# Key rows stored by pair, and the placing product of a recurrence as two wide matmuls over masked values

## The edit

Key rows lie in HBM by pair of batch and half first and by step second, so that a chunk of one pair is one run of 16 x 32 x 4 = 2048 bytes, where a whole chunk was one run of 8192 bytes; the tile that takes them has the same order. The masks are built so that the keys are masked by the position within a pair (`own_first`) and the values by half (`own_half`), where before the keys alone were masked four ways. The placing product is one matmul of 128 columns for each 64 partitions, where it was two of 64 columns. The value parts are read by VectorE and no longer by TensorE, so their tile comes free earlier, and the load of values is issued one chunk earlier, with that of the keys.

```diff
-                        sp.dma_start(kr_d[:, m * P:(m + 1) * P, b * HH + h, :].rearrange("j t n -> t j n"),
+                        sp.dma_start(kr_d[:, b * HH + h, m * P:(m + 1) * P, :].rearrange("j t n -> t j n"),
...
+                nc.vector.tensor_reduce(out=own_half[:, :], in_=own_rows[:, :].rearrange("p (h e) -> p h e", e=TWO), op=ALU.add, axis=AXX)
+                nc.vector.tensor_reduce(out=own_first[:, :], in_=own_rows[:, :].rearrange("p (h e) -> p e h", e=TWO), op=ALU.add, axis=AXX)
...
-        k_row = sb("rc_k_row", [P, 2, TC, PAIRS, RN])
+        k_row = sb("rc_k_row", [P, 2, PAIRS, TC, RN])
...
-        k_blk = sb("rc_k_blk", [P, 2, TC, B, HH * TWO, RN], BF16)
+        k_blk = sb("rc_k_blk", [P, 2, TC, B, TWO, RN], BF16)
+        v_blk = sb("rc_v_blk", [P, 2, TC, B, HH, RV], BF16)
...
-                eng.dma_start(k_row[RN * j:RN * (j + 1), c % 2, :, :, :].rearrange("p t x n -> p (t x n)"),
-                              bc(kr_d[j, c * TC:(c + 1) * TC].rearrange("t x n -> (t x n)").unsqueeze(0), RN, TC * PAIRS * RN)).then_inc(row_in[c % 2], 16)
+                eng.dma_start(k_row[RN * j:RN * (j + 1), c % 2, :, :, :].rearrange("p x t n -> p x (t n)"),
+                              bc(kr_d[j, :, c * TC:(c + 1) * TC, :].rearrange("x t n -> x (t n)").unsqueeze(0), RN, PAIRS, TC * RN)).then_inc(row_in[c % 2], 16)
...
-                    eng.wait_ge(arg_ps[i], (c - 1) * TC + FIRST + i)
+                    eng.wait_ge(arg_ps[0], (c - 2) * TC + FIRST + i)
...
-                if 0 < c < CHUNKS - 1:
-
-                    for b in range(B):
-                        sp.wait_ge(arg_ps[b], last_step(c - 1))
-                    load_values(sp, c + 1, paced=True)
                 if c + 2 < CHUNKS:
                     sp.wait_ge(blk_ready, prepared(c))
+                    load_values(sp, c + 2, paced=True)
                     load_keys(sp, c + 2, paced=True)
...
-                nc.vector.tensor_tensor(lean[:, at, :, :], lean[:, at, :, :], k_row[:, s, at, :, :],
+                nc.vector.tensor_tensor(lean[:, at, :, :], lean[:, at, :, :], k_row[:, s, :, at, :].rearrange("p x t n -> p t x n"),
                                         ALU.subtract).then_inc(lean_ready, 1)
...
-                for r in range(HH * TWO):
-                    last = nc.vector.tensor_scalar(k_blk[:, s, at, :, r, :], k_lean[:, s, at, :, :], own_rows[:, r:r + 1], None, ALU.mult)
+                for e in range(TWO):
+                    nc.vector.tensor_scalar(k_blk[:, s, at, :, e, :], k_lean[:, s, at, :, :], own_first[:, e:e + 1], None, ALU.mult)
+                dve.wait_ge(values_in[s], (c // 2 + 1) * VALUES_LD)
+                for h in range(HH):
+                    last = nc.vector.tensor_scalar(v_blk[:, s, at, :, h, :], v_lean[:, s, at, :, :], own_half[:, h:h + 1], None, ALU.mult)
                 last.then_inc(blk_ready, 1)
...
-                if t % TC == 0 and b == 0:
-                    pe.wait_ge(values_in[c % 2], (c // 2 + 1) * VALUES_LD)
...
-                for h in range(HH):
-                    for i in range(P // HALF):
-                        at = slice(HALF * i, HALF * (i + 1))
-                        nc.tensor.matmul(ps[at, 2 * b + t % 2, h * RV:(h + 1) * RV],
-                                         k_blk[at, c % 2, t % TC, b, TWO * h:TWO * (h + 1), :].rearrange("r e n -> r (e n)"),
-                                         v_lean[at, c % 2, t % TC, b, :], start=(h == 0), stop=False, skip_group_check=True)
+                for i in range(P // HALF):
+                    at = slice(HALF * i, HALF * (i + 1))
+                    nc.tensor.matmul(ps[at, 2 * b + t % 2, 0:HH * RV].rearrange("p (h v) -> p h v", v=RV),
+                                     k_blk[at, c % 2, t % TC, b, :, :].rearrange("r e n -> r (e n)"),
+                                     v_blk[at, c % 2, t % TC, b, :, :], start=True, stop=False, skip_group_check=True)
```

More of the change, by code:

```diff
@@ L1156, in recurrence_masks @@
     sb, _ = alloc(nc, ctx, "rcm_")
-    return {"same4": sb("same4", [P, J, RN]), "row_heads": sb("row_heads", [P, P // J, HH * TWO]),
+    return {"same4": sb("same4", [P, J, RN]), "row_heads": sb("row_heads", [P, P // J, HH * TWO]), "own_half": sb("own_half", [P, HH]), "own_first": sb("own_first", [P, TWO]),
             "same_n": sb("same_n", [P, RN]), "own": sb("own", [P, J]), "own_two": sb("own_two", [P, TWO]),
@@ L1180, in projections @@
         w_qk, wv, c_qk, cv, wa, a_log, dt_b = (w[n] for n in ("w_qk", "wv", "c_qk", "cv", "wa", "a_log", "dt_b"))
-        same4, row_heads, same_n, own, own_two, own_rows = (
-            masks[n] for n in ("same4", "row_heads", "same_n", "own", "own_two", "own_rows"))
+        same4, row_heads, same_n, own, own_two, own_rows, own_half, own_first = (
+            masks[n] for n in ("same4", "row_heads", "same_n", "own", "own_two", "own_rows", "own_half", "own_first"))
         wa_rep, a_exp = sb("pr_wa_rep", [P, HH, J, RN]), sb("pr_a_exp", [P, HH])
@@ L1490, in place_masks @@
                 nc.vector.tensor_reduce(out=same_n[:, :], in_=same4[:, :, :].rearrange("p j n -> p n j"), op=ALU.add, axis=AXX)
-                nc.vector.tensor_reduce(out=own_rows[:, :], in_=row_heads[:, :, :].rearrange("p r j -> p j r"), op=ALU.add, axis=AXX)
+                link(nc.vector.tensor_reduce(out=own_rows[:, :], in_=row_heads[:, :, :].rearrange("p r j -> p j r"), op=ALU.add, axis=AXX))
+                nc.vector.tensor_reduce(out=own_half[:, :], in_=own_rows[:, :].rearrange("p (h e) -> p h e", e=TWO), op=ALU.add, axis=AXX)
+                nc.vector.tensor_reduce(out=own_first[:, :], in_=own_rows[:, :].rearrange("p (h e) -> p e h", e=TWO), op=ALU.add, axis=AXX)
                 link(nc.vector.tensor_reduce(out=own[:, :], in_=same4[:, :, :], op=ALU.add, axis=AXX))
@@ L1645, in recurrence @@
         sq_out = sb("rc_sq_out", [P, 2, TC // TWO, HH, RV])
-        same_n, own, own_two, own_rows = (masks[n] for n in ("same_n", "own", "own_two", "own_rows"))
+        same_n, own, own_two, own_half, own_first = (masks[n] for n in ("same_n", "own", "own_two", "own_half", "own_first"))
         ps = ctx.enter_context(nc.psum_tensor("rc_ps", [P, 8, 512], F32))
@@ L1773, in less_rank_one @@
                     dve.wait_ge(row_in[s], (c // 2 + 1) * ROW_LD)
-                nc.vector.tensor_tensor(k_row[:, s, at, :, :], k_row[:, s, at, :, :],
-                                        bc(kcol[:, :, :, now].rearrange("p b h t -> p t (b h)").unsqueeze(3), P, n, PAIRS, RN),
+                nc.vector.tensor_tensor(k_row[:, s, :, at, :], k_row[:, s, :, at, :],
+                                        bc(kcol[:, :, :, now].rearrange("p b h t -> p (b h) t").unsqueeze(3), P, PAIRS, n, RN),
                                         ALU.mult).then_inc(rank_ready, 1)
                 dve.wait_ge(rank_ready, done)
-                nc.vector.tensor_tensor(lean[:, at, :, :], lean[:, at, :, :], k_row[:, s, at, :, :],
+                nc.vector.tensor_tensor(lean[:, at, :, :], lean[:, at, :, :], k_row[:, s, :, at, :].rearrange("p x t n -> p t x n"),
                                         ALU.subtract).then_inc(lean_ready, 1)
@@ L2102, in hybrid @@
     out_stored = nc.alloc_semaphore("out_stored")
-    kr_d = scratch("kr_d", [J, T, PAIRS, RN])
+    kr_d = scratch("kr_d", [J, PAIRS, T, RN])
     kp_d = scratch("kp_d", [TWO, PARTS, HH * TWO, T, B, RN], BF16)
```

## The computation

```python
def step(S, inp):
    k_t, v_t, q_t, d_t = inp
    kn = k_t / (jnp.linalg.norm(k_t, axis=-1, keepdims=True) + EPS_NORM)
    qn = q_t / (jnp.linalg.norm(q_t, axis=-1, keepdims=True) + EPS_NORM)
    retrieved = jnp.einsum('bhnv,bhn->bhv', S, kn)
    delta = v_t - retrieved
    S = jnp.tanh(d_t[..., None, None] * S + kn[..., None] * delta[..., None, :])
    Sq = jnp.einsum('bhnv,bhn->bhv', S, qn)
    out = Sq * (Sq * jax.nn.sigmoid(Sq))
    return (S, out)
```

## Where the time went without the edit

| what | value |
|---|---|
| median of three runs | 1206.66 us |
| the profiled execution | 1206.87 us, span 1204.8 us on its slowest core |
| spans of the 8 cores | 1194.4 to 1204.8 us |
| TensorE busy, instructions | 914.2 us (76%), 15494 matmuls |
| VectorE, ScalarE busy | 755.1 us (63%), 542.9 us (45%) |
| advance (L1874), matmuls | 8192 records, 412.5 us busy, 228 ns each |
| place (L1864), matmuls | 4096, 256.4 us busy, 192 ns each |
| look-up (L1891), matmuls | 2048 records, 108.5 us busy, 276 ns each |
| tanh (L1848) | 1024, 284.4 us busy, 278 ns each |
| key rows, transfers | 128 of 256 KB |
| instruction packets | 127, 2.08 MB |

### Its profile

How to read it: one execution, slowest core, us unless ns; L and a number is a source line. 1 busy time by engine, 2 the same in 40 slices (tenths; PEclk the granted TensorE clock), 3 DMA queues, 4 the chain that set the end, 5 groups by cost and what they waited for, 6 DMA issues and landing times. The chain is left out here.

```text
span 1204.8 us, 39360 instructions; the slowest of 8 cores (1194.4 to 1204.8 us)
## 1 busy us (share of the span) xinstructions
PE 914.2 (76%) x15494; PEld 632.9 (53%) x15494; DVE 755.1 (63%) x961; ACT 542.9 (45%) x1527; POOL 256.6 (21%) x193
## 2 busy tenths in 40 slices
PE   6586676865782378989888898888888889567775
PEld 2132234632331157777776677676777767245642
DVE  2899962783766376765766667567676671434783
ACT  3775502244556024444444454444444445741244
POOL 5457742564433000000000000000000000122560
PEclk9699897796886689999999999999999999677776
DMA  3000001000029942432333433334344321100000
GB/s 84 1 0 1 1 14 57 1 1 1 1 34 110 115 111 75 98 106 72 99 96 86 108 87 95 97 86 102 86 97 100 85 66 26 23 1 1 1 1 17
DMA packets 89014, 67.46 MB, mean 56 GB/s; under 512 B 73729, under 2 KB 78466, under 8 KB 84610
## 3 DMA queue, kind: packets, MB, share of 16 engines
q1 hardware_dynamic: 82490, 63.72, 24.2%
q10 hardware_dynamic: 6344, 1.23, 0.9%
HBM read 54.44 MB, written 10.49 MB: 54 GB/s over the span
## 5 line engine op out<-in xcount | busy, mean ns | idle before, releaser
L1874 PE MATMUL rc_ps<-rc_state,rc_step_m 64*64 64x64 f32 x8192 | 412.5, 228 | 56.4 <-issue 20.5
L1848 ACT ACTIVATE rc_state<-rc_ps 128x128 f32<-128x128 f32 x1024 | 284.4, 278 | 323.9 <-PE rc_ps L1874 303.4
L1874 PEld LDWEIGHTS rc_ps<-rc_state,rc_step_m 64*64 64x64 f32 x8192 | 340.1, 135 | 139.3 <-issue 137.1
L1864 PE MATMUL rc_ps<-rcp_v_lean,rc_k_blk 64*64 64x64 bf16 x4096 | 256.4, 192 | 18.2 <-issue 9.6
L1864 PEld LDWEIGHTS rc_ps<-rcp_v_lean,rc_k_blk 64*64 64x64 bf16 x4096 | 196.1, 109 | 20.1 <-issue 19.5
L1815 DVE COPY rc_sq_out<-rc_ps 128x512 f32<-128x512 f32 x64 | 44.2, 691 | 203.4 <-PE rc_ps L1891 203.4
L1952 POOL TENSOR_TENSOR po_y<-po_o,po_rms 128x512 f32<-128x512 f32 x4 | 6.3, 1564 | 675.1 <-DVE po_rms L2044 675.1
L1891 PE MATMUL rc_ps<-rc_state,rc_q_blk 128*8 128x128 f32 x2048 | 108.5, 276 | 5.4 <-issue 4.9
L1011 PE MATMUL f_ps<-f_qk,ident 128*128 128x256 f32 x256 | 76.5, 470 | 24.2 <-DVE f_qk L874 24.2
L277 POOL TENSOR_TENSOR ss_prod<-ss_state,ss_c_all 128x512 f32<-128x512 f32 x64 | 80.1, 1279 | 39.1 <-ACT ss_c_all L302 22.1
L715 POOL TENSOR_TENSOR f_pv<-f_s,f_v 128x2048 f32<-128x2048 f32 x16 | 71.9, 4500 | 70.0 <-ACT f_s L769 70.0
(11 more groups left out here) (257 smaller groups left out, 1014.3 us busy)
## 6 DMA issues: line engine op xcount, KB each, us to landing
rc_k_row<-kr_d SPq DMA_DIRECT2D x128, 256.0 KB, 4.0
rcp_v_lean<-vp_d SPq DMA_DIRECT2D x62, 144.0 KB
rcp_k_lean<-kp_d SPq DMA_DIRECT2D x186, 24.0 KB
sq_d<-rc_sq_out SPq DMA_DIRECT2D x128, 32.0 KB
vp_d<-pr_v_parts SPq DMA_DIRECT2D x6, 384.0 KB, 5.0
by_token<-sq_d SPq DMA_DIRECT2D x32, 64.0 KB, 4.0
kp_d<-pr_k_parts SPq DMA_DIRECT2D x8, 192.0 KB, 8.2
prw_cv<-in_L_attn_b_v_conv_w SPq DMA_DIRECT2D x1, 1024.0 KB, 5.5
```

Source lines behind the costliest of these rows:

```text
L1848: act.activation(state[:, b, (t + 1) % RING, :, :], ps[:, 2 * b + t % 2, 0:HH * RV].rearrange("p (h v) -> p h v", v=RV), ACT.Tanh).then_in ...
L1864: nc.tensor.matmul(ps[at, 2 * b + t % 2, h * RV:(h + 1) * RV], k_blk[at, c % 2, t % TC, b, TWO * h:TWO * (h + 1), :].rearrange("r e n -> r ...
L1874: last = nc.tensor.matmul(ps[at, 2 * b + t % 2, h * RV:(h + 1) * RV], step_m[at, c % 2, t % TC, b * HH + h, :, :].rearrange("p e n -> p (e ...
```

## On the chip

The edit cost 4.4% of the run time.

The kernel became slower: 1262.86 us median (1251.74 to 1271.94) against 1206.09 us, a ratio of 1.044 with a 95% interval of 1.037 to 1.052. The forecast was 1179 us. The profiled execution took 1261.24 us, with spans of 1236.8 to 1259.1 us on the eight cores. In some executions the cores of one die run at a lower granted clock and take some per cent longer; ratios and their intervals leave these out.

A forecast was written before the change was run, and what follows sets the result against it. The prediction took the recurrence's 512 dependent steps as the bound, with TensorE stalling for instructions. Gains of 9, 13 and 8 us against a cost of 2 us made 28 us less: 1179 us, between 1155 and 1202 us.

The forecast's parts named there:

- the term for the packets: Recurrence: remaining stalls, 54 us, shortened by about a quarter as packets before a fetch go from 8 KB to 2 KB: 13 us.
- The way to the other side: Four times as many row packets delay fetches 0.2 us on about 100 stalls, placing gains nothing: about 1220 us; slower 0.08.
- The reading of the stalls: Recurrence: 0.124 us a step, 63 us over 512 steps, is TensorE waiting for its instructions behind the row transfers.
- fewer instructions: Recurrence: four placing matmuls and four weight loads fewer a step, a seventh fewer TensorE instructions and stalls: 9 us.
- the look-up steps: Every second step, where TensorE's queue sets the pace by 0.13 us: two wider placings give back perhaps 0.03 us, 8 us.
- The added work on VectorE: Recurrence: two products of 2048 elements in place of two of 1024, 1 us a chunk, hidden in VectorE's idle time.
- The head of the recurrence: Start of the recurrence, where VectorE now waits for the values too: a cost of 2 us.

## Looking back

### Why the prediction was wrong

**The cause of the loss is where the key rows lie in HBM.** The change stores them by pair, with 512 steps of 128 bytes for each pair, so that the four runs which one partition reads lie exactly 64 KB apart. The four loads of a chunk, one for each head, lie 256 KB apart, as they did before the change; new is that all 16 runs of a chunk now lie at multiples of 64 KB, where there were four runs of 8 KB at multiples of 256 KB. The kernel took 1262.9 us where it had taken 1206.1. With 2 KB of unused room behind each pair's rows (66 KB from run to run, called the other pitch below) and nothing else changed, the changed kernel took 1168.2 us. The same line took 1305.1 us to 1208.7 where the rows alone had been changed:

| median, us | rows in one run of 8 KB | four runs of 2 KB, 64 KB apart | four runs of 2 KB, 66 KB apart |
|---|---|---|---|
| placing as before | 1208 | 1305 | 1209 |
| placing as changed | 1169 | 1263 | 1168 |

The pitch costs 94 to 97 us in either row, and the placing gains 39 to 42 us in any column. The change is the sum of the two: 1208 us, less about 40, plus about 94, is about 1263 us.

**How a slow load reaches TensorE.** Row loads of 256 KB landed in 5.7 us where they took 3.9, and others that the change doesn't touch came later as well (5.9 us, from 4.1). Among the late ones were the packets of 16 KB with TensorE's next instructions. TensorE ran out of them and stood still, up to 8.15 us at a time; in five holes of 5 to 8 us the first matmul came 1.3 to 1.5 us after the end of such a packet, and in all 135 pauses over 2 us, on eight cores, 0.9 to 1.7 us after it. Steps of more than 3 us went from 1.5 to 16.8 a core. The granted clock, 0.98 between 500 and 600 us before, was 0.86 after with the holes in it, and an advance behind a hole took 0.69 us and not 0.45. With the other pitch the clock was at 1.00 in the same window. The Trainium skill (page "Runtime: NRT & Kernel Launch", section "Instruction fetch mechanics") has instructions come in blocks of 16 KiB, and the cost of crossing from one block to the next mostly hidden. The size agrees with the trace, 16384 bytes; the cost does not, since five of these blocks cost 5 to 8 us each. By the same skill (page "HBM Reference", section "Latency") an access takes 0.2 us on average and 2 us under high load. No run here measures a single access, and load alone is not what delays here: between 500 and 900 us the changed kernel moved 84 GB/s and its rows landed in 5.7 us, and with the other pitch it moved 98 GB/s and they landed in 4.0 us.

**What meets what.** With only the four heads' loads moved off their pitch of 256 KB the kernel took 1186.3 us, so most of the loss needs loads of different heads under way together; the four runs inside a load account for about 18 us. The pitch of 256 KB does no harm by itself: with the rows in their old place the heads lie 256 KB apart too, and with the new placing that kernel took 1168.6 us, the same as with everything apart. With the pitch kept and the loads issued two steps apart it took 1202.2 us. Together these say that the runs slow one another when many of them lie at multiples of 64 KB and are in flight at once. Which part of the memory they share was not shown, nor which other distances are bad, nor how small a shift is enough: only 2 KB was tried. Nor was it tested whether the loads of different cores meet (every run used all eight), whether it matters that each run is read 32 times, once for each partition, or whether the unused room helps in part because it can move the tensors behind it in HBM.

**The step that failed** was the term for the packets. The prediction said that a fetch of instructions stands behind row packets, and that packets of 2 KB in place of 8 KB would shorten the remaining stalls by a quarter, 13 us. It looked at the size of the packets and never at the addresses that they read, though the diff shows both; the pitch stood in no term. The size is worth nothing: with the rows alone changed and the other pitch the kernel took 1.0015 (0.9992 to 1.0039) times the time before. The pitch that came with it cost 94 us. The way to the other side was named with the right chain, slower transfers and later fetches, but for the wrong reason, four times as many packets. Its price was a quarter of what came: 1220 us is 14 us above the time before, and the kernel ended 57 us above it.

**The reading of the stalls was right.** The prediction found that a step takes 0.124 us more on average than steps without a stall do, and put that down to TensorE waiting for instructions behind row transfers. The traces bear it out. In the kernel before, on the slowest core, the 25 pauses over 0.85 us between starts of matmuls in the recurrence all end 1.2 to 1.8 us behind a packet of instructions. And slower row transfers took the longest wait from 1.6 us to 8.1 us (waits of TensorE's weight loads between 500 and 900 us).

**The placing was right in kind and too small.** Its two terms, 9 us from fewer instructions and 8 us from the look-up steps, made 17 us; with the placing changed alone the kernel took 1168.6 us, 40 us less than before, 37 us of them in the recurrence (means of eight cores). The look-up steps, every second one, gave what was forecast: 1.10 us became 1.07, 9.5 us over the recurrence (half the 512 steps, 0.037 us each). The rest, 27 us and not 9, came off the stalls. Beyond the undisturbed pace the recurrence lost 61 us before and 34 us with the placing alone, while the packets of instructions in it fell from 116 to 100 a core. So, if all of that time is put down to them, there are not only a seventh fewer, each also costs 0.34 us and not 0.53. A likely reason is that 122 matmul records, the load of one packet, last for 5.1 steps of 24 and no longer 4.4 steps of 28, so that the next packet has 0.7 us more to arrive. That was not isolated: the load of values was moved in the same edit.

**The two small terms.** The added work on VectorE was put at 1 us a chunk and hides; it was 0.5 us (2 x 746 + 2 x 480 ns against 4 x 479 ns) and hides. The head of the recurrence was put at 2 us, for a wait of VectorE on the values; the first tanh comes at 432.6 us before and at 432.4 us with the placing alone (means of eight cores), so that wait costs nothing. In the whole change the first tanh comes at 438.9 us, and with the other pitch at 431.4 us: the slow rows cost some 7 us there too.

### What to carry to other kernels

When a layout in HBM is changed, write down the distance between runs that are read together, inside one load and between loads that are under way at the same time, and where many of them lie at multiples of one round distance, as of 64 KB here, try some unused room: one line was worth 94 us, and nothing in the page of the profile names it. Count both distances together, since 256 KB between loads alone did no harm here. The sign to look for is a longer time to landing of all loads, also those that weren't changed, together with slices without DMA traffic while loads are outstanding. An engine with thousands of unrolled instructions depends on transfers too, since its instructions come by them: what slows transfers shows up as "issue" in front of it. Merging small matmuls can pay twice, in the queue (9.5 us here) and, by the likely reading above, in the fetches (27 us).

### What the runs showed of the hardware

- Loads of 256 KB, four to a chunk, whose 16 runs of 2 KB lay at multiples of 64 KB landed in a median of 5.7 us; with 66 KB between the runs, 4.0 us, at the same size of packets. In one stretch four of them took a median of 7.8 us, with slices in which no packet moved. Four runs of 8 KB at multiples of 256 KB landed in 3.9 us.
- A broadcast load of 256 KB to 32 partitions took the same time in runs of 2048 bytes as in runs of 8192: 4.0 and 3.9 us.
- A packet of 16 KB with instructions that came late stopped TensorE for up to 8.15 us, and matmuls began again 0.9 to 1.7 us after its end. With the rows in their old place each such packet still cost an estimated 0.5 us on average (61 us over 116 packets), and 0.3 us (34 over 100) where the engine needed one less often.
- Holes of some us lowered the granted clock of the next steps: 0.86 between 500 and 600 us, with holes of 7.8, 8.2 and 5.1 us in it, and 1.00 in the same window of the kernel with the other pitch. Behind a hole of 4.95 us it was 0.50 for some 4 us, where it had been 1.00 ahead of it.
